# Experts' rows by indirect DMA through DRAM instead of one-hot matmuls, and a search of nine steps

## The chip, the cores and the metric

One NeuronCore of one Trainium2 chip runs the whole program. The metric is the device time of one execution in microseconds (us). The engines are TensorE (PE; PEld is its weight load), VectorE (DVE), ScalarE (ACT), GpSimd (POOL) and SyncE (SP), each with its own queue of instructions; DMAs are issued by one of them and run beside them. Semaphores order the engines.

## The reference

Two transformer layers on x of 8 × 128 tokens with 128 channels. Layer 0 is attention with rotary embedding and an MLP; layer 1 is attention with normalised heads and eight experts that each choose their 128 best tokens. The last part is what the change is about (g is a layer norm, `tok` is 1024 × 128, E = 8, k_cap = 128):

```
tok = x.reshape(-1, d)
gate = jax.nn.softmax(tok @ Wgate.T, axis=-1)
k_cap = bs // E
vals, idx = jax.lax.top_k(gate.T, k_cap)
idx_flat = idx.T.reshape(-1)
w = vals.T
g = _ln(tok[idx_flat], mlp_g, mlp_b).reshape(k_cap, E, d)
y = jnp.einsum('ked,ehd->keh', g, fc1s) + b1s
y = jax.nn.gelu(y, approximate=True)
y = jnp.einsum('keh,edh->ked', y, fc2s) + b2s
y = y * w[..., None]
tok = tok.at[idx_flat].add(y.reshape(-1, d))
```

A token can be chosen by several experts or by none.

## The kernel before

It is one block with a hand-written program for each engine; what an engine does next stands in the order of its code, and a `wait_ge` on a semaphore holds it there. All activations stay in SBUF.

*Layer 0* (0 to about 120 us) works through the 8 batches. *Layer 1's attention* is a loop of 32 turns, one for each batch and group of four heads. On TensorE `turn1(n)` runs stages of several turns together: `qk1` of turn n (L469 to L471, three matmuls for a product split in two parts), the scores of turn n−3 (`scores1`, L504), the value product of turn n (`v1_product`, L469 to L471 again, into `low`, 256 wide), values, projection, and the transposes of the probabilities (L512) and of `qkn` (L494). DVE reduces the scores to a row maximum (L912) and behind that makes `qkn` (L929) of a later turn. POOL has two instructions in a turn (L1392, L1398).

*Gate and search.* After the loop the gate's softmax is computed and transposed (L598). Each expert needs its 128th largest gate. The bits of a gate are split into two halves of 15 (L1018 to L1022), and each half is found in five steps of three bits. In a step four candidates are tried: DVE counts two (`search`, L1033), ScalarE two (`signs`, L1280), TensorE adds the counts up over partitions (L605; six more matmuls at L608 follow in every step), and DVE narrows the candidates (L1036 to L1040). Between the halves DVE links them by five operations (L1045 to L1051). Beside the search POOL normalises the tokens (`zx`, L1409), and ScalarE and POOL split them and the gates into three bf16 parts.

*Slots.* Two masks (above and equal to the threshold) are transposed (L612); matmuls rank the ties (L618 to L625), DVE picks (L1062, L1064), matmuls rank again, and DVE writes each token's slot in each expert, or 0 (L1067).

*Gather by matmul.* S[token, slot] is a one-hot matrix for each of 8 token tiles and 8 experts, 64 of them: DVE makes 48 (L1071), POOL 16 (L1426). TensorE gathers rows as zpart × S (L640), transposes S (L645) for the way back, and gathers the weights (L650). *Experts*: hidden (L659), gelu on ScalarE (L1315), out (L667), then weight and bias on DVE (`yw`, L1079) and a split in three parts. *Scatter by matmul*: for every tile 24 matmuls add the experts' rows (L676), DVE adds the residual (L1095), and SP stores the output in two halves (L282).

Of the kernel before, what the change touches and what calls it, by code (L numbers as in the profile page):

```python
# [9 lines left out]
I32 = mybir.dt.int32  # L10
ALU = mybir.AluOpType
# [3 lines left out]
P = 128  # L15
# [82 lines left out]
def program(nc, t):  # L98
    with ExitStack() as ctx:
# [64 lines left out]
        oT1 = sb("oT1", [2, 2 * NG, L])  # L164

# [29 lines left out]
        cand, cand_from, fitting = sb("cand", [TRIES // 2 + 1]), sb("cand_from", [TRIES // 2 + 1]), sb("fitting", [1])
        fits = sb("fits", [TRIES])
        masksT = sb("masksT", [2, P], BF16)
        masks = sb("masks", [2, NTE], BF16)
        tied = sb("tied", [NTE], BF16)
        chosen = sb("chosen", [NTE], BF16)  # L200
        slot1 = sb("slot1", [NTE])
        ident_b, before_b, ones_b = sb("ident_b", [P], BF16), sb("before_b", [P], BF16), sb("ones_b", [P], BF16)
        iota_b, same_b = sb("iota_b", [P], BF16), sb("same_b", [2, P], BF16)
        zpart = sb("zpart", [3, NT, C], BF16)
        gr, gpart = sb("gr", [NTE]), sb("gpart", [NTE, 3], BF16)
        weight = sb("weight", [E])
        hidE = hid[:].rearrange("p c (e s) -> p e c s", e=NG)
        bw, yw, yr = sb("bw", [E, C]), sb("yw", [2, C]), sq[:].rearrange("p (a i c) -> p a i c", a=2, i=2)
        ypart = kx[:, 0:3, :, :].rearrange("p g h l -> p g (h l)").bitcast(BF16).rearrange("p g (e c) -> p g e c", e=E)
# [20 lines left out]
        masksT_done, masks_ready, masks_done, tie_rank_ready, chosen_link, chosen_done = sem("masksT_done"), sem("masks_ready"), sem("masks_done"), sem("tie_rank_ready"), sem("chosen_link"), sem("chosen_done")  # L230
        slots_ready, slots_done, s_dve, s_pool, cast_done = sem("slots_ready"), sem("slots_done"), sem("s_dve"), sem("s_pool"), sem("cast_done")
        zx_done, zcast, zrest, gcast, grest = sem("zx_done"), sem("zcast"), sem("zrest"), sem("gcast"), sem("grest")
        gathered, xgT_done, weight_ready, weight_done, st_ready, st_done = sem("gathered"), sem("xgT_done"), sem("weight_ready"), sem("weight_done"), sem("st_ready"), sem("st_done")
        hidE_ready, hidE_done, y_ready, yw_done, scattered, final_done = sem("hidE_ready"), sem("hidE_done"), sem("y_ready"), sem("yw_done"), sem("scattered"), sem("final_done")
        signed = sem("signed")
        xT_done2, bw_done, y_parts = sem("xT_done2"), sem("bw_done"), sem("y_parts")
        y_part, y_rest = [sem("y_part0"), sem("y_part1")], [sem("y_rest0"), sem("y_rest1")]
# [24 lines left out]
        def _(sp):  # L262
# [16 lines left out]
            for i in range(2):  # L279
                sp.wait_ge(final_done, NT // 2 * (i + 1))  # L280
                half = slice(i * NT // 2, (i + 1) * NT // 2)
                sp.dma_start(t["out"][half].rearrange("b t c -> t b c"), x[:, half, :]).then_inc(s_out, 16)  # L282
            sp.wait_ge(s_out, 32)

        @block.tensor
        def _(pe):
# [313 lines left out]
            pe.wait_ge(cast_done, 1)  # L600
            for k in range(2 * STEPS):
                pe.wait_ge(counted, V_TRIES * (k + 1))
                pe.wait_ge(signed, (TRIES // 2 - V_TRIES) * (k + 1))
                for a in range(2):
                    mm = pe.matmul(bank[4][:, a * TRIES // 2:(a + 1) * TRIES // 2], same_b[:, a, :], count[:], start=True, stop=True)  # L605
# [7 lines left out]
            tr.then_inc(masks_ready, 1)  # L613
            pe.wait_ge(masks_done, 1)

            def ranks(ps, m, more):

                pe.matmul(ps[:, 0:NTE], before_b[:], m[:, 0:NTE], start=True, stop=False, skip_group_check=True)  # L618
                for i in range(1, NT):
                    mm = pe.matmul(ps[:, i * E:NTE], ones_b[:], m[:, 0:NTE - i * E], start=False, stop=(not more and i == NT - 1), skip_group_check=True)  # L620
                return mm
# [32 lines left out]
            for e in range(E + 1):  # L654
# [6 lines left out]
                if e > 0:  # L661
                    pe.wait_ge(hidE_done, NCH * e)
                    if e == 1:
                        pe.wait_ge(weight_done, 1)
# [844 lines left out]
```

## Time and profile before

| | us |
|---|---|
| median of 3 runs | 339.97 |
| lowest, highest run | 338.11, 341.59 |
| profiled execution | 338.37 |
| its span | 336.5 |
| busy PE, DVE, ACT, POOL | 284.8, 230.7, 208.5, 158.1 |

The span is what the profiler saw from first to last instruction, 1.87 us less than the execution's own time. Busy shares are means over stages that have different limits: TensorE is busy 85% of the span, but it is full only in layer 1's loop, and in the search hardly anything is full. The TensorE clock granted over the span was 0.944 of full speed in the mean.

### The profile page before, as it was taken

How to read it: one execution, taken by the hardware profiler on the slowest of the kernel's cores; microseconds unless marked ns; L12 is line 12 of the kernel's file. 1: busy time of each engine (PE TensorE's matmuls, PEld its weight loads, DVE VectorE, ACT ScalarE, POOL GpSimd, SP SyncE). 2: the span in 40 equal slices, each digit the busy share in tenths (PEclk: the TensorE clock that was granted, in tenths of full speed). 3: DMA queues.
4: the chain of work that ended last, by engine and by line, in shares of the span. 5: the costliest groups of instructions: out<-in, count | busy, mean ns of one | idle time of the engine just before them, and what ended most of it. 6: DMA issues, size and time to landing. Idle time of an engine off the chain costs nothing.

```text
span 336.5 us, 7145 instructions
## 1 busy us (share of the span) xinstructions
PE 284.8 (85%) x2445; PEld 216.2 (64%) x2445; DVE 230.7 (69%) x699; ACT 208.5 (62%) x596; POOL 158.1 (47%) x171
## 2 busy tenths in 40 slices
PE   2879899998574767899999999999999467899986
PEld 2546666666444455677778888777777233458976
DVE  4353888889557467998888888888861685911651
ACT  3036788888730726887778787877774466256600
POOL 1343334447322145776666666666631950835000
PEclk9985999999997998999999999999999757799999
DMA  7990000000000000000000000000000000000002
GB/s 244 426 418 34 4 2 2 0 3 1 3 0 2 0 0 0 1 3 2 2 0 4 0 2 0 2 4 0 2 0 3 2 0 2 1 2 2 0 2 64
DMA packets 4291, 10.41 MB, mean 31 GB/s; under 512 B 416, under 2 KB 2848, under 8 KB 3872
## 3 DMA queue, kind: packets, MB, share of 16 engines
q1 hardware_dynamic: 4256, 9.96, 7.7%
q8 instruction: 20, 0.33, 0.4%
q14 instruction: 15, 0.12, 0.1%
HBM read 9.43 MB, written 0.52 MB: 30 GB/s over the span
## 4 chain that ended last, share of the span: by engine, by line
PE 62%; DVE 16%; issue 8%; ACT 6%; POOL 5%; DMA 1%; SPq 0%; ACTq 0%; DVEq 0%
PE high L536 6%; PE low L525 5%; PE pair L504 5%; PE high L512 4%; PE high L494 4%; PE low L640 4%; PE low L469 3%; DVE neg_max L733 3%; PE high L340 3%; PE low L676 3%; POOL head_rstd L1392 2%; PE pair L329 2%; PE low L309 2%; PE high L659 2%; ACT hits L1280 2%
## 5 line engine op out<-in xcount | busy, mean ns | idle before, releaser
L1392 POOL TENSOR_TENSOR head_rstd<-head_var,minus_half 128x8 f32<-128x8 f32 x32 | 52.4, 1638 | 15.5 <-DVE head_var L923 15.5
L1398 POOL TENSOR_TENSOR prob<-prob,rinv 128x512 f32<-128x512 f32 x32 | 33.3, 1042 | 30.6 <-DVE rinv L948 30.6
L1218 ACT ACTIVATE prob<-pair,neg_max 128x128 f32<-128x128 f32 x128 | 36.4, 373 | 1.4 <-DVE neg_max L912 1.1
L1120 ACT ACTIVATE prob<-pair,neg_max 128x128 f32<-128x128 f32 x88 | 25.1, 389 | 9.2 <-DVE neg_max L733 9.2
L1232 ACT ACTIVATE oT<-low 128x256 f32<-128x256 f32 x32 | 12.4, 387 | 22.9 <-PE low L525 22.6
L912 DVE TENSOR_REDUCE neg_max<-pair 128x4 f32<-128x512 f32 x32 | 22.1, 691 | 5.8 <-PE pair L504 5.5
L494 PE MATMUL high<-const_sb,qkn 128*128 128x128 f32 x128 | 20.0, 280 | 5.9 <-DVE qkn L929 5.9
L1331 POOL TENSOR_TENSOR rope_a<-qk,const_sb 128x256 f32<-128x256 f32 x8 | 5.8, 730 | 39.7 <-DVE qk L718 39.7
L936 DVE TENSOR_SCALAR qkT<-high,cols_sb 128x256 f32<-128x256 f32 x32 | 17.4, 544 | 10.3 <-PE high L494 9.9
L504 PEld LDWEIGHTS pair<-qkT 64*128 64x128 f32 x256 | 16.8, 186 | 11.6 <-issue 11.6
L1368 POOL TENSOR_TENSOR rstd<-var_eps,minus_half 128x4 f32<-128x4 f32 (+1 forms) x5 | 5.7, 1138 | 37.6 <-DVE var_eps L779 30.0
L504 PE MATMUL pair<-qkT 64*128 64x128 f32 x256 | 22.9, 297 | 0.4 <-ACT prob L1218 0.3
L942 DVE TENSOR_REDUCE rsum<-prob 128x4 f32<-128x512 f32 x32 | 21.7, 677 | 2.2 <-ACT prob L1218 2.2
L536 PE MATMUL high<-wout_sb,oT 128*128 128x128 f32 x128 | 22.7, 300 | 0.1
L1210 ACT ACTIVATE qkT<-high,q_bias,q_gain 128x256 f32<-128x256 f32 x32 | 18.1, 566 | 6.9 <-DVE qkT L936 6.6
L917 DVE TENSOR_REDUCE sumsq<-sq 128x8 f32<-128x512 f32 x32 | 21.7, 677 | 0.0
L525 PE MATMUL low<-probT,v 128*64 128x128 f32 x256 | 21.0, 285 | 0.0
L329 PE MATMUL pair<-kx,qT 32*128 32x256 f32 x88 | 19.7, 421 | 1.4 <-ACT prob L1120 1.2
L340 PE MATMUL high<-const_sb,prob 128*128 128x128 f32 x128 | 20.2, 296 | 0.7 <-ACT probT L1126 0.7
L1226 ACT ACTIVATE probT<-high 128x512 f32<-128x512 f32 x32 | 20.2, 631 | 0.9 <-PE high L512 0.9
L536 PEld LDWEIGHTS high<-wout_sb,oT 128*128 128x128 f32 x128 | 16.7, 190 | 5.4 <-issue 5.4
L494 PEld LDWEIGHTS high<-const_sb,qkn 128*128 128x128 f32 x128 | 14.9, 143 | 7.6 <-DVE qkn L929 7.6
(256 smaller groups left out, 790.3 us busy)
## 6 DMA issues: line engine op xcount, KB each, us to landing
fc1s_sb<-in_fc1s SPq DMA_DIRECT2D x1, 2048.0 KB, 13.8
fc2s_sb<-in_fc2s SPq DMA_DIRECT2D x1, 2048.0 KB, 18.2
wqk_sb<-in_wqk SPq DMA_DIRECT2D x1, 1024.0 KB, 7.9
x_sb<-in_x SPq DMA_DIRECT2D x1, 512.0 KB, 4.2
fc_w_sb<-in_fc_w SPq DMA_DIRECT2D x2, 256.0 KB, 5.7
wv_sb<-in_wv SPq DMA_DIRECT2D x1, 512.0 KB, 8.6
wout_sb<-in_wout SPq DMA_DIRECT2D x1, 512.0 KB, 9.4
b2s_sb<-in_b2s SPq DMA_DIRECT2D x1, 512.0 KB, 18.9
```

Of the source, the lines that this page charges most:

```text
L329: mm = pe.matmul(s_ps(b, i)[:, two * 2 * L:(two + 1) * 2 * L], qT0[r, b % 2, :], kx[r, b % 2, 2 * two:2 * two + 2, :], start=True, stop=True)
L340: tr = pe.transpose(pT_ps[i % 2][:, r * L:(r + 1) * L], prob[:, i, r * L:(r + 1) * L], ident)
L494: tr = pe.transpose(tp1_ps[:, i * L:(i + 1) * L], qkn[:, i * P:(i + 1) * P], ident)
L504: mm = pe.matmul(s1_ps[odd][:, i * L:(i + 1) * L], qkT1[rows_, g, i, :], qkT1[rows_, g, 2 + i, :], start=True, stop=True)
L525: mm = pe.matmul(o1_ps[odd * HD1:(odd + 1) * HD1, i * L:(i + 1) * L], v1[:, b % 2, g, h * HD1:(h + 1) * HD1], probT[:, g % 2, h * L:(h + 1 ...
L536: mm = pe.matmul(proj1_ps[:, 0:C], oT1[:, b % 2, i, :], wout[:, i, :], start=(i == 0), stop=(i == 2 * NG - 1))
L912: dve.tensor_reduce(neg_max[:, g, :].rearrange("p (a i) -> p a i", a=2), s1_pair, AX, ALU.max, negate=True).then_inc(max1_done, 1)
L917: dve.reduce_sum(sumsq[:], sq[:].rearrange("p (h d) -> p h d", d=HD1), AX).then_inc(sumsq_done, 1)
L1120: ex = act.activation(prob[:, i, r * L:(r + 1) * L], s_ps(b, i)[:, r * L:(r + 1) * L], ACT.Exp, bias=neg_max[:, i, r:r + 1])
L1218: ex = act.activation(prob[:, g, (2 * i + a) * L:(2 * i + a + 1) * L], s1_ps[a][:, i * L:(i + 1) * L], ACT.Exp, bias=neg_max[:, g, 2 * a + ...
L1392: pool.tensor_tensor(head_rstd[:], head_var[:], minus_half[:], ALU.pow).then_inc(hrstd_done, 1)
L1398: pool.tensor_tensor(p, p, bc(rinv[:, g, :], [P, HG, L], 2), ALU.mult).then_inc(normed1, 1)
```

## The change

1. *Loop.* In `turn1` the value product moves ahead of the scores.
2. *Search.* Five candidates a step (three on DVE, two on ScalarE) and a radix of 11 find both halves in 5 + 4 = 9 steps. The low half is split off during step 0 (`save_low`), and one operation links the halves.
3. *Slots.* One matmul over both masks, on top of two that run beside, ranks sure tokens and ties together; two DVE operations make the slot.
4. *Gather by DMA.* SP stores the normalised rows and their gates to a DRAM tensor `tokens` (1024 rows of 136). All 64 one-hot matrices are made on DVE, expert by expert (`choose`). Eight matmuls of two columns turn an expert's S into the ids of its tokens (`find_ids`), DVE saves them (`save_ids`), and POOL fetches 128 rows with an indirect DMA. The rows, with the weight in a column, are transposed on TensorE (`rowsT`), and ScalarE scales them.
5. *Scatter by DMA.* POOL adds each expert's 128 weighted rows by an indirect accumulating DMA to `out`, which SP has filled with x (even experts), or to a zeroed `odd` (odd experts). Each waits for the one two before it, which has the same target. At the end POOL adds `odd` to `out` by one accumulating DMA of 512 KB. The bf16 splits, the gather and scatter matmuls, the transposes of S and the residual adds go.

```
+LOW_BITS = 13
+PHASES = (5, 4)
+STEPS = sum(PHASES)
+N_TRIES, V_TRIES = 5, 3
+RADIX = 2 * N_TRIES + 1
...
+            sp.wait_ge(zero_set, 1)
+            sp.dma_start(t["odd"].rearrange("(t p) c -> p t c", p=P), bc(zero[:], [P, NT, C], 1)).then_inc(zero_stored, 16)
+            sp.wait_ge(res1_done, B)
+            sp.dma_start(t["out"].rearrange("b t c -> t b c"), x[:]).then_inc(x_stored, 16)
+            sp.wait_ge(zx_done, NT + 1)
+            sp.dma_start(t["tokens"].rearrange("(t p) c -> p t c", p=P), zx[:]).then_inc(rows_stored, 16)
...
                 if n < NT1:
                     qk1(*group(n))
+                if n < NT1:
+                    v1_product(*group(n))
                 if 0 <= n - 3 < NT1:
                     scores1(*group(n - 3))
-                if n < NT1:
-                    v1_product(*group(n))
...
+            pe.matmul(bank[5][:, 0:2 * NTE], before_b[:], masks[:].rearrange("p a n -> p (a n)"), start=False, stop=True, skip_group_check=True).then_inc(slots_ready, 1)
+
+            def find_ids(e):
+
+                pe.wait_ge(s_done, NT * (e + 1))
+                wait(pe, ids_done, e - 1)
                 for tile in range(NT):
...
+                    mm = pe.matmul(bank[2 + e % 2][:, 0:2], S[:, tile, e, :], ids_b[:, tile, :], start=(tile == 0), stop=(tile == NT - 1))
+                mm.then_inc(ids_ready, 1)
+
+            def rowsT(e):
+                pe.wait_ge(gathered[e], 16)
+                wait(pe, xgT_done, e - 1)
+                pe.transpose((bank[4], bank[0])[e % 2][:, 0:P], xg[:, e, 0:C], ident).then_inc(xgT_ready, 1)
...
+            for e in range(NG):
+                find_ids(e)
             pe.wait_ge(s_moe, 48)
+            rowsT(0)
             for e in range(E + 1):
+                if e + NG < E:
+                    find_ids(e + NG)
+                if e + 1 < E:
+                    rowsT(e + 1)
...
+                    hidden_e(e)
                 if e > 0:
...
+                    out_e(e - 1)
...
+                    if n == 0:
+                        save_low()
...
+            dve.scalar_tensor_tensor(keys[:], key_hi[:], cand[:, 0:1], key_lo[:], ALU.subtract, ALU.add).then_inc(key_done, 1)
...
+            dve.scalar_tensor_tensor(placed[:], bank[5][:, 0:2 * NTE].rearrange("p (a n) -> p a n", a=2), 1.0, masks[:], ALU.add, ALU.mult).then_inc(placed_done, 1)
+            dve.wait_ge(placed_done, 1)
+            dve.tensor_tensor(slot1[:], placed[:, 0, :], placed[:, 1, :], ALU.add).then_inc(slots_done, 1)
...
+            choose(0)
+            for e in range(1, E):
+                choose(e)
+                save_ids(e - 1)
+            save_ids(E - 1)
+            for e in range(E):
+                dve.wait_ge(gathered[e], 16)
+                wait(dve, yw_done, e - 1)
+                dve.tensor_scalar(bw[:, e % 2, :], b2s[:, e * C:(e + 1) * C], xg[:, e, C + e:C + e + 1], None, ALU.mult).then_inc(bw_done, 1)
+                dve.wait_ge(y_ready, e + 1)
...
+            for e in range(E):
+                pool.wait_ge(ids_done, e + 1)
+                pool.indirect_dma_start(xg[:, e, :], None, token_rows, bass.IndirectOffsetOnAxis(ids[:, e:e + 1], 0)).then_inc(gathered[e], 16)
+
+            pool.wait_ge(x_stored, 16)
+            pool.wait_ge(zero_stored, 16)
+            for e in range(E):
+                pool.wait_ge(yw_done, e + 1)
+                wait(pool, added[e % 2], 16 * (e // 2))
+                pool.indirect_dma_start(sums[e % 2], bass.IndirectOffsetOnAxis(ids[:, e:e + 1], 0), yw[:, e, :], None, compute_op=ALU.add).then_inc(added[e % 2], 16)
+            for odd in range(2):
+                pool.wait_ge(added[odd], 16 * (E // 2))
+            pool.dma_start(sums[0], sums[1], accum_op=ALU.add, max_dma_last_dim=4096).then_inc(s_out, 16)
```

On TensorE a turn of the layer 1 loop has, in the kernel before, the product for queries and keys (`wqk`), the scores (`pair<-qkT`), the value product (`wv`) and the values:

```order
L469 MATMUL high<-wqk_hi,h_hi 128x512 [waits qkn_done,h_split]
L470 MATMUL high<-wqk_lo,h_hi 128x512
L471 MATMUL high<-wqk_hi,h_lo 128x512
L504 MATMUL pair<-qkT 128x128 [waits exp1_done,qT1_done]
L504 MATMUL pair<-qkT 128x128 x3
L469 MATMUL low<-wv_hi,h_hi 128x256 [waits oT1_done,v1_done]
L470 MATMUL low<-wv_lo,h_hi 128x256
L471 MATMUL low<-wv_hi,h_lo 128x256
L525 MATMUL low<-probT,v 64x128 [waits pT1_done]
```

In the changed kernel the same turn on TensorE (the lines are two further down):

```order
L471 MATMUL high<-wqk_hi,h_hi 128x512 [waits qkn_done,h_split]
L472 MATMUL high<-wqk_lo,h_hi 128x512
L473 MATMUL high<-wqk_hi,h_lo 128x512
L471 MATMUL low<-wv_hi,h_hi 128x256 [waits oT1_done,v1_done]
L472 MATMUL low<-wv_lo,h_hi 128x256
L473 MATMUL low<-wv_hi,h_lo 128x256
L506 MATMUL pair<-qkT 128x128 [waits exp1_done,qT1_done]
L506 MATMUL pair<-qkT 128x128 x3
L527 MATMUL low<-probT,v 64x128 [waits pT1_done]
```

The three value matmuls, with their wait, now stand between the query product and the scores.

On POOL the end of the program is, in the kernel before, the splits, the 16 one-hot compares and the weighted biases (`bw`):

```order
L1417 TENSOR_TENSOR pg<-gates,zpart 128x512 [waits zcast,zx_done]
L1417 TENSOR_TENSOR pg<-gates,zpart 128x512 [waits zcast]
L1417 TENSOR_TENSOR pg<-pg,zpart 128x512 [waits zrest,zcast] x2
L1419 TENSOR_TENSOR gr<-gate,gpart 128x64 [waits gcast]
L1422 TENSOR_TENSOR gr<-gr,gpart 128x64 [waits grest,gcast]
L1426 TENSOR_SCALAR S<-iota_b,slot 128x128 [waits slots_done]
L1426 TENSOR_SCALAR S<-iota_b,slot 128x128 x15
L1431 TENSOR_SCALAR bw<-b2s_sb,weight 128x128 [waits moe_loaded,weight_done]
L1431 TENSOR_SCALAR bw<-b2s_sb,weight 128x128 x7
```

In the changed kernel the end of POOL's program is the gathers (`xg<-tokens`), the scatters and the merge:

```order
L1371 COPY zx<-gate 128x8x8 [waits gate_done]
L1376 DMA xg<-tokens,ids 128x136 [waits ids_done,rows_stored]
L1376 DMA xg<-tokens,ids 128x136 [waits ids_done] x7
L1383 DMA out<-yw,ids 1024x128 [waits yw_done,zero_stored,x_stored]
L1383 DMA odd<-yw,ids 1024x128 [waits yw_done]
L1383 DMA out<-yw,ids 1024x128 [waits added_even,yw_done]
L1383 DMA odd<-yw,ids 1024x128 [waits added_odd,yw_done]
L1383 DMA out<-yw,ids 1024x128 [waits added_even,yw_done]
L1383 DMA odd<-yw,ids 1024x128 [waits added_odd,yw_done]
L1383 DMA out<-yw,ids 1024x128 [waits added_even,yw_done]
L1383 DMA odd<-yw,ids 1024x128 [waits added_odd,yw_done]
L1386 DMA out<-odd 128x1024 [waits added_odd,added_even]
```

POOL computes nothing more for the experts; it issues 17 DMAs in this order.

On TensorE the experts begin, in the kernel before, with two hidden products (`fc1s_sb`) behind the rows of four experts at once, then outputs (`fc2s_sb`) and hidden products in turn:

```order
L659 MATMUL high<-qkT,fc1s_sb 128x128 [waits xgT_done,moe_loaded]
L659 MATMUL high<-qkT,fc1s_sb 128x128 x3
L659 MATMUL high<-qkT,fc1s_sb 128x128 [waits xgT_done]
L659 MATMUL high<-qkT,fc1s_sb 128x128 x3
L667 MATMUL pair<-fc2s_sb,hid 128x128 [waits weight_done,hidE_done]
L667 MATMUL pair<-fc2s_sb,hid 128x128 x3
```

In the changed kernel the ids of later experts (`ids_b,S`) and the transposes of fetched rows (`const_sb,xg`) stand between them on TensorE:

```order
L633 MATMUL high<-const_sb,xg 128x128 [waits gathered0,moe_loaded]
L627 MATMUL pair<-ids_b,S 128x2 [waits ids_done,s_done]
L627 MATMUL pair<-ids_b,S 128x2 x7
L633 MATMUL low<-const_sb,xg 128x128 [waits gathered1]
L639 MATMUL high<-xgT,fc1s_sb 128x128 [waits xgT_done]
L639 MATMUL high<-xgT,fc1s_sb 128x128 x3
L627 MATMUL pair<-ids_b,S 128x2 [waits ids_done,s_done]
L627 MATMUL pair<-ids_b,S 128x2 x7
L633 MATMUL high<-const_sb,xg 128x128 [waits xgT_done,gathered2]
L639 MATMUL high<-xgT,fc1s_sb 128x128 [waits xgT_done]
L639 MATMUL high<-xgT,fc1s_sb 128x128 x3
L646 MATMUL high<-fc2s_sb,hid 128x128 [waits hidE_done]
```

The first hidden product now waits for the fetched rows of the first two experts, and the ids of experts 4 to 7 stand behind gathers.

## Rows read from the trace of the kernel before

**Rows 1.** Windows: us; PE, PEld, DVE, ACT, POOL busy (count); PEclk, DMA share, GB/s.

```profile
146.60:246.60 100.00, 99.64 (x856) 78.85 (x857) 85.09 (x199) 80.64 (x231) 66.39 (x50) 1.00 0.01 2
264.50:283.90 19.40, 13.49 (x80) 7.51 (x80) 13.89 (x85) 13.07 (x50) 10.10 (x13) 0.56 0.00 1
283.90:286.94 3.04, 1.43 (x29) 0.88 (x26) 1.34 (x7) 0.92 (x2) 0.00 (x0) 1.00 0.00 0
286.94:305.50 18.56, 17.36 (x176) 10.68 (x176) 8.55 (x49) 8.92 (x10) 10.54 (x16) 0.91 0.00 1
305.50:321.70 16.20, 15.44 (x138) 15.07 (x139) 7.61 (x39) 9.65 (x33) 4.68 (x8) 1.00 0.01 2
321.70:336.50 14.80, 10.86 (x186) 10.17 (x183) 4.22 (x20) 0.00 (x0) 0.00 (x0) 0.99 0.13 37
```

**Rows 2.** Timeline of the loop's start-up, PE and DVE: start us, us, instruction.

```profile
133.30 0.69 DVE L912 TENSOR_REDUCE neg_max<-pair 128x4 f32<-128x512 f32 x1 [0.21 <-PE pair L504]
133.99 0.66 DVE L929 TENSOR_TENSOR qkn<-high,head_rstd 128x512 f32<-128x512 f32 x1
134.71 0.66 PE L494 MATMUL high<-const_sb,qkn 128*128 128x128 f32 x4 [0.91 <-DVE qkn L929]
...
135.99 0.71 PE L504 MATMUL pair<-qkT 64*128 64x128 f32 x8
136.64 0.39 PE L469 MATMUL low<-wv_hi,h_hi 128*128 128x256 f32 x1
137.10 0.60 PE L512 MATMUL high<-const_sb,prob 128*128 128x128 f32 x4
...
148.08 0.67 DVE L929 TENSOR_TENSOR qkn<-high,head_rstd 128x512 f32<-128x512 f32 x1
```

**Rows 3.** Timeline of search and slots.

```profile
273.49 1.07 DVE L1045 TENSOR_SCALAR above<-key_hi,cand 128x128 f32<-128x128 f32 x1
...
275.58 0.35 DVE L1033 TENSOR_SCALAR_CACHE_REDUCE hits<-keys,const_sb 128x128 bf16<-128x128 f32 x1
...
280.57 0.40 ACT L1280 ACTIVATE hits<-keys,cand 128x128 bf16<-128x128 f32 x1 [0.59 <-DVE cand L1040]
...
281.60 0.19 PE L605 MATMUL high<-count,same_b 128*128 128x4 bf16 x2 [0.17 <-ACT hits L1280]
...
282.24 0.35 DVE L1033 TENSOR_SCALAR_CACHE_REDUCE hits<-keys,cand 128x128 bf16<-128x128 f32 x1
...
285.70 0.22 DVE L1062 SCALAR_TENSOR_TENSOR tied<-high,masks 128x64 bf16<-128x64 f32 x1 [0.78 <-PE high L625]
...
286.68 0.23 DVE L1067 SCALAR_TENSOR_TENSOR slot<-high,chosen 128x64 f32<-128x64 f32 x1 [0.53 <-PE high L620]
```

**Rows 4.** One-hot compares: by source line (min/median/max ns, when), then DVE's timeline.

```profile
L1071 DVE TENSOR_SCALAR S<-iota_b,slot x48: 239/265/368, 286.9 to 295.1; 128x128 bf16<-128x128 bf16 x48
L1426 POOL TENSOR_SCALAR S<-iota_b,slot x16: 598/702/706, 287.0 to 296.9; 128x128 bf16<-128x128 bf16 x16
...
286.94 8.40 DVE L1071 TENSOR_SCALAR S<-iota_b,slot 128x128 bf16<-128x128 bf16 x48
```

**Rows 5.** Busy time by stage, as in the first group, early in the gather.

```profile
289.00:292.00 3.00, 3.00 (x14) 1.61 (x13) 3.00 (x20) 1.01 (x1) 3.00 (x6) 0.51 0.01 3
```

**Rows 6.** DMA issues: transfer, queue, count, KB each, us to landing.

```profile
x_sb<-in_x SPq DMA_DIRECT2D x1, 512.0 KB, 4.2
out<-x_sb SPq DMA_DIRECT2D x2, 256.0 KB, 3.0
cols_sb<-in_cols SPq DMA_DIRECT2D x1, 33.5 KB, 3.9
```

**Rows 7.** Timeline of three POOL instructions.

```profile
79.92 2.36 POOL L1371 TENSOR_TENSOR fg<-gates,rows_sb 128x1024 f32<-128x1024 f32 x1
...
83.35 0.20 POOL L1376 MEMSET ones_b<- 128x128 bf16 x1
...
98.64 1.01 POOL L1368 TENSOR_TENSOR rstd<-var_eps,minus_half 128x4 f32<-128x4 f32 x1 [11.28 <-DVE var_eps L779]
```

More of the change, by code:

```diff
@@ L278, in _ @@
             sp.dma_start(b2s[:], t["b2s"].partition_broadcast(P)).then_inc(s_moe, 16)
[L279 to L283, printed above, removed]
+            sp.wait_ge(zero_set, 1)
[4 more added lines that the diff above has]
+            sp.dma_start(t["tokens"].rearrange("(t p) c -> p t c", p=P), zx[:]).then_inc(rows_stored, 16)
+            sp.wait_ge(zero_stored, 16)
+            sp.wait_ge(x_stored, 16)
+            sp.wait_ge(s_out, 16)
         @block.tensor
@@ L613, in _ @@
             tr.then_inc(masks_ready, 1)
+            R = slice(0, NTE)
+            pe.matmul(bank[5][:, 0:2 * NTE], in_tile[R, 0:1].broadcast_to([NTE, P]), prior_b[R, :, :].rearrange("p a n -> p (a n)"), start=True, stop=False, skip_group_check=True)
+            pe.matmul(bank[5][:, NTE:2 * NTE], in_tile[R, 1:2].broadcast_to([NTE, P]), prior_b[R, 0, :], start=False, stop=False, skip_group_check=True)
             pe.wait_ge(masks_done, 1)
[L616 to L621, printed above, removed]
@@ new lines, in rowsT, with hidden_e @@
+            def rowsT(e):
+                pe.wait_ge(gathered[e], 16)
+                wait(pe, xgT_done, e - 1)
+                pe.transpose((bank[4], bank[0])[e % 2][:, 0:P], xg[:, e, 0:C], ident).then_inc(xgT_ready, 1)
+            def hidden_e(e):
+                pe.wait_ge(xgT_done, e + 1)
+                wait(pe, hidE_done, NCH * (e - 1))
+                for c in range(NCH):
+                    mm = pe.matmul(bank[5 + e % 2][:, c * CAP:(c + 1) * CAP], fc1s[:, e, c * P:(c + 1) * P], xgT[:, e % 2, :], start=True, stop=True)
+                mm.then_inc(hidE_ready, 1)
@@ L1451, in constants @@
     put("same", same.reshape(P, 2 * P))
-    tries = np.zeros((P, STEPS, TRIES // 2 + 1))
-    for step in range(STEPS):
-        for i in range(TRIES // 2):
-            tries[:, step, i + 1] = (2 * i + 1 + (np.arange(P) >= P // 2)) * TRIES ** (STEPS - 1 - step)
+    tries = np.zeros((P, STEPS, N_TRIES + 1))
+    for phase, steps in enumerate(PHASES):
+        for step in range(steps):
+            n = sum(PHASES[:phase]) + step
+            for i in range(N_TRIES):
+                tries[:, n, i + 1] = (2 * i + 1 + (np.arange(P) >= P // 2)) * RADIX ** (steps - 1 - step)
     tries[:, :, V_TRIES + 1:] -= 0.5
+    tries[:, 0:PHASES[0], :] *= 2 ** LOW_BITS
+    put("ids", np.stack([np.tile(np.arange(P)[:, None], (1, B)), np.tile(np.arange(B) * P, (P, 1))], 2).reshape(P, -1))
     put("tries", tries.reshape(P, -1))
-    at_most = np.full((2, TRIES // 2), B * L - CAP + 0.5)
+    at_most = np.full((2, N_TRIES), B * L - CAP + 0.5)
     at_most[:, V_TRIES:] = B * L - 2 * CAP + 1
-    put("fit_at", np.tile(at_most.reshape(1, TRIES), (P, 1)))
+    put("fit_at", np.tile(at_most.reshape(1, 2 * N_TRIES), (P, 1)))
     return c
```

280 lines of the change are left out of this document (88 added, 192 removed).

## The prediction

> **What bounds the kernel now.** I read the busy time by stage first, then the order of start-up and search in time, then the one-hot compares and the DMA issues. In the attention loop TensorE is full: 99.64 of 100 us, and POOL's 50 instructions there, two in each turn, make 25 turns of 4.0 us [rows 1]. Nothing off TensorE can shorten that stretch. After 264.5 us four stages follow one another, and each waits for the last of the one before: the search (19.40), masks and slots (3.04), gather (18.56), experts (16.20) and scatter with the stores (14.80) [rows 1]. From the first one-hot compare at 286.94 to the span's end at 336.5 it is 49.6 us; this tail is what the change rebuilds. Its three TensorE stages are busy 17.36 of 18.56, 15.44 of 16.20 and 10.86 of 14.80 us [rows 1], so before, TensorE sets the tail. The profiled execution took 338.37 us (span 336.5 and 1.87 around it); the median of the three runs is 1.6 higher, at 339.97. Sums are against 338.37.
>
> **The loop: v1 ahead of the scores.** In start-up the bound is not TensorE but a circle of waits. Scores release the row maximum (133.30), behind it DVE makes qkn (133.99), that releases its transposes (134.71), and the next scores start at 135.99 [rows 2]. From qkn to qkn four turns take 148.08 − 133.99 = 14.09, so 3.52 a turn, less than the 4.0 of the full loop. The value product now stands inside this circle: its three matmuls hold TensorE from 136.64 to 137.10, 0.46 us [rows 2]. The circle becomes about 4.0 a turn, which the full turns already take. So the full turns cost nothing, their cover being TensorE's own work, and about six start-up turns pay 0.46 each: **+2.9**. Bounds: 0, if the work that start-up turns push into the loop is done earlier instead, and +4 if eight turns pay.
>
> **Search: nine steps for ten.** A step is 282.24 − 280.57 = 1.67 us, counted by the start of its readings [rows 3]. The step's matmuls at 281.60 come 1.03 after that start and are released by ScalarE's second reading [rows 3]; ScalarE keeps two. DVE goes from two tries to three, 3 × 0.35 = 1.05 at most by the 0.35 of one at 275.58 [rows 3], which is as long. So a step stays near 1.68. The link between the two halves falls from 275.58 − 273.49 = 2.09 (five DVE operations) to one, 0.35. Of the four operations that prepare the key, two move behind the first step's tries; what that saves ahead of the search and what it adds in step 0 I let cancel. New: 9 × 1.68 + 0.35 = 15.5 for 19.40: **−3.9**. Bounds: −0.7 if the third try lengthens every step by its whole 0.35 (9 × 0.35 = 3.2 dearer), and −4.3 if the moved operations are hidden. The casts of POOL and ScalarE that go lay beside the search and are worth nothing.
>
> **Masks and slots.** One matmul replaces two rounds of them. Between the ties at 285.70 and the slots at 286.68 lay 0.98 us of add, second round and wait [rows 3]. It goes, and one more DVE add of some 0.2 comes: **−0.8**, bounds −0.4 and −1.2.
>
> **The tail.** I count from the first one-hot compare.
> - *Choice and ids.* 48 compares took 8.40 us on DVE, 0.175 each [rows 4]; eight make an expert: 1.4, with 0.2 for saving its ids 1.6 a piece. ids(0) come at 3.1, since its eight matmuls and the next eight compares lie between; ids(1) at 4.7. POOL's 16 compares go.
> - *Issue on POOL.* No indirect DMA is in the trace. POOL's shortest instruction takes 0.20 us, its longest 2.36, and one that does 128 rows of four elements 1.01 [rows 7]. An issue makes 128 addresses, so I take the last as nearest: 1.2, with bounds 0.2 and 2.4.
> - *Landing.* From issue to landing 256 KB took 3.0, 33.5 KB in small rows 3.9, 512 KB 4.2 [rows 6]. For a gather of 128 rows of 544 bytes I take 3.0, for a scatter that also reads its target 3.3; bounds 2.4 (an estimate, 0.6 under the shortest row for its fewer bytes) and 3.9.
> - *First experts.* gather(1) lands at 4.7 + 1.2 + 3.0 = 8.9. Then five half experts stand ahead of find_ids(7) on TensorE. A half took 16.20 / 16 = 1.0 at a granted clock of 1.00 [rows 1]. From 289 to 292 TensorE ran at 0.51, that is at 1.2 of its 2.4 GHz [rows 5]; as the new tail leaves it idle more than the old, I count the first four halves double: 9.2 with a transpose. find_ids(7), the last ids and the first weighted row on DVE add 1.2: the first weighted rows are ready at 19.3, scatter(0) issues at 19.6. DVE's whole queue of bias and weighting stands behind the last save, so this delay is everybody's.
> - *Scatters.* Each waits for the one two before it, so there are four rounds in either of two chains: 4 × (1.2 + 3.3) = 18.0, and 1.3 for the odd chain, which starts later: 38.9. TensorE's remaining experts (eleven halves, 11 us) lie under the 18.
> - *Merge.* 512 KB from DRAM to DRAM with an add: the 512 KB row is 4.2, three times it is 12.6; I take 1.2 + 5.8 = 7.0, nearer the row.
>
> That ends at **45.9** for 49.6: **−3.7**. What is hidden: the three new stores on SP (zeros, x, token rows) land at about 268 by a row of 4.2, and the first gather issues near 285, so 15 us of search and choice cover them. POOL's new setup (a fill, a copy, two products) fits in the 11.28 idle us ahead of 98.64 [rows 7].
>
> Sum: 338.37 + 2.9 − 3.9 − 0.8 − 3.7 = 332.9. I forecast **333**.
>
> One rule speaks to the dearest term. The rows, all of SyncE's queue, give 3.0 us for 256 KB and 3.9 for 33.5 KB [rows 6]. The Trainium skill's page "DMA: Bandwidth & Descriptors", section "Anatomy of one DMA — SWDGE (gpsimd) path", puts a DMA that GpSimd issues at about 2.0 us plus bytes over 436e3. By that rule a scatter's 64 KB costs 2.2 us and the sum is about 322, rival 1's; the rows are longer than it in each case (2.6 for 256 KB), and my sum follows them.
>
> **Rivals.**
> 1. *Cheap DMAs.* At an issue of 0.2 and a landing of 2.4 a round is 2.6, and the experts set the pace instead: gather(1) lands 1.6 earlier, the fifth half is done at 16.5, eleven more end at 27.5, the last weighted row comes 1.2 later, then 2.6 and a merge of 4.4 (the 512 KB row and 0.2): 35.7. With the loop, search and slots together at −1.8 the sum is 338.37 − 1.8 − 13.9 = 322.7. For it: POOL's short instructions are 0.20 [rows 7]. Against: no landing in rows 6 is under 3.0.
> 2. *POOL's queue decides (slower).* All 16 indirect DMAs go through POOL one by one. At an issue of 2.4 and a landing of 3.9 a round is 6.3, the merge 9.0. The eight gathers occupy POOL until 3.1 + 8 × 2.4 = 22.3, when scatter(0) can issue; 22.4 + 25.2 + 2.4 + 9.0 = 59.0, which is 9.4 over the old tail: 338.37 − 1.8 + 9.4 = 346.0. With my other terms unchanged the change loses from 19.6 + 4r + 1.3 + 7.0 = 51.4 on, a round r of 5.9. For it: POOL is the slowest engine per element in all its work here (2.36 for 1024 elements a partition), and 3.9 was seen for a transfer of many small rows [rows 6, 7]. Against: its 1.01 row.
> 3. *DVE keeps POOL from issuing.* If the compares on DVE hold up POOL's issuing, the gathers start when DVE first pauses. That is after choose(5), since save(4) waits for find_ids(4), which stands behind the transpose of expert 0's rows on TensorE: 6 × 1.4 + 4 × 0.2 = 9.2. gather(1) then lands at 9.2 + 2 × 1.2 + 3.0 = 14.6 instead of 8.9, +5.7: 338.6, no change. POOL's compare beside DVE's takes 702 ns in the median and 598 at the least [rows 4], so sharing cost it 17%, and it was never shut out. The Trainium skill's page "SBUF — State Buffer", box "The 'DVE blocks DMA' trap", says that DVE operations in a two-port mode keep GpSimd from writing descriptors; by that rule this rival's 338.6 would be the result.
> 4. *The loop costs nothing*, as its filler work only moves: 330.0. I keep this inside the forecast's range.
>
> **How the numbers follow.** Forecast 0.42 (its own range 327 to 338), rival 2 0.30, rival 1 0.15, rival 3 0.13. About 1% is what a measurement of this kernel tells from no change, so the bounds are 336.6 and 343.4. Faster: 0.37 of the forecast, all of rival 1, 0.01 of rival 3: 0.53. Same: 0.05 of the forecast, 0.09 of rival 3 and 0.06 of rival 2's milder forms: 0.20. Slower: 0.24 of rival 2 and 0.03 of rival 3, whose +5.7 can be more: 0.27. The range of 322 to 350 takes in rival 1's and rival 2's centres and the bounds of issue and landing; under 0.2 is left out, rounds over 7 us above all.
>
> **What would show it.** In the changed profile: qkn to qkn in start-up near 4.0 instead of 3.52; nine search steps of 1.67 to 1.70 and one link operation; slots about 2.2 after the last step; gathers issuing 1.6 us apart and POOL's time for each near 1.2; scatters in four rounds of 4.5; the merge 7 us. I am wrong if the scatter rounds are under 3 or over 6 us, if the gathers wait for DVE to pause, if a search step is 1.9 or more, or if the merge passes 10.

## The result

The changed kernel takes 325.56 us (median of 4 runs, 322.74 to 328.34) where the kernel before takes 339.97: a ratio of 0.955, 95% interval 0.946 to 0.964. It is faster, by 14.4 us where the prediction had 7.0, so about twice as much. The profiled execution took 322.74 with a span of 320.9; against the profiled execution of before (338.37, span 336.5) that is 15.6 less. The run of 328.34 had a granted clock of 0.903, for 0.914 to 0.924 in the others; the ratio leaves it out, and stages are compared from their own starts. The difference divides by stage as follows, each stage from the first instruction that waits for the one before it:

| stage | before | after | measured | predicted |
|---|---|---|---|---|
| to the first operation on the transposed gates | 263.48 | 260.59 | −2.9 | +2.9 |
| keys and search | 20.4 | 16.2 | −4.2 | −3.9 |
| masks and slots | 3.04 | 2.15 | −0.9 | −0.8 |
| tail, from the first one-hot compare | 49.6 | 41.9 | −7.6 | −3.7 |

Two terms came out close to what was measured, one has the wrong sign, and one has half the measured size. The windows of the changed kernel by stage (us; busy PE, PEld, DVE, ACT, POOL with their counts; granted clock, DMA share, GB/s):

```profile
146.60:246.60 100.00, 99.19 (x893) 83.64 (x891) 87.38 (x208) 85.62 (x242) 69.02 (x52) 1.00 0.01 2
261.18:276.82 15.64, 9.95 (x72) 6.00 (x72) 13.14 (x93) 8.69 (x37) 5.51 (x8) 0.78 0.12 36
276.82:278.97 2.15, 0.77 (x8) 0.27 (x5) 1.36 (x8) 0.72 (x2) 0.00 (x0) 0.97 0.03 8
278.97:295.60 16.63, 11.04 (x114) 10.36 (x115) 12.23 (x73) 5.48 (x17) 6.99 (x8) 0.59 0.12 31
295.60:306.62 11.02, 10.29 (x88) 9.75 (x87) 4.56 (x15) 7.01 (x24) 8.77 (x6) 1.00 0.28 30
306.62:320.90 14.28, 0.00 (x0) 0.00 (x0) 0.00 (x1) 0.00 (x0) 5.59 (x4) 0.60 0.41 55
```

Read the first line beside the loop's line in [rows 1]. TensorE is as full as before (99.19 for 99.64 of 100), yet it got through 893 matmul records for 856. The same kinds of matmuls in nearly the same mix take less of TensorE's time: "busy" had hidden a cost.

Where it was is seen in the loop's timeline of the changed kernel, one full turn on TensorE and, above it, two start-up turns by the instruction that makes qkn:

```profile
135.12 0.66 DVE L912 TENSOR_TENSOR qkn<-high,head_rstd 128x512 f32<-128x512 f32 x1
...
138.93 0.66 DVE L912 TENSOR_TENSOR qkn<-low,head_rstd 128x512 f32<-128x512 f32 x1
...
201.80 0.40 PE L473 MATMUL low<-wqk_hi,h_lo 128*128 128x512 f32 x1
202.03 0.28 PE L471 MATMUL low<-wv_hi,h_hi 128*128 128x256 f32 x1
202.15 0.27 PE L472 MATMUL low<-wv_lo,h_hi 128*128 128x256 f32 x1
202.26 0.28 PE L473 MATMUL low<-wv_hi,h_lo 128*128 128x256 f32 x1
202.47 0.72 PE L506 MATMUL pair<-qkT 64*128 64x128 f32 x8
...
206.29 0.72 PE L506 MATMUL pair<-qkT 64*128 64x128 f32 x8
```

From scores to scores a full turn is 206.29 − 202.47 = 3.82, and over 20 turns it is 3.80 in most, for 4.00 before. A start-up turn is 138.93 − 135.12 = 3.81, for 3.52 [rows 2]. The value product, now right behind the query product, holds TensorE from 202.03 to 202.47 and its first matmul takes 0.28. In the kernel before it took 0.39, and only the first one, which the groups by line and shape show (count, busy us, mean ns). Before, in 160 to 240 us:

```profile
L469 PE MATMUL low<-wv_hi,h_hi 128*128 128x256 f32 x20 | 7.7, 386 | 0.0
L470 PE MATMUL low<-wv_lo,h_hi 128*128 128x256 f32 x19 | 5.3, 280 | 0.0
```

After, the same stretch:

```profile
L471 PE MATMUL low<-wv_hi,h_hi 128*128 128x256 f32 x21 | 5.9, 279 | 0.0
L472 PE MATMUL low<-wv_lo,h_hi 128*128 128x256 f32 x21 | 5.8, 277 | 0.0
```

So 107 ns went there. The starts say the same: the second value matmul started 0.22 after the first, and now starts 0.12 after it. Another 0.1 went behind the query product: its last matmul was followed by the scores 0.33 later, and is now followed by the value product 0.23 later. The timeline of before, for one full turn:

```profile
202.72 0.40 PE L471 MATMUL low<-wqk_hi,h_lo 128*128 128x512 f32 x1
203.05 0.71 PE L504 MATMUL pair<-qkT 64*128 64x128 f32 x8
203.70 0.39 PE L469 MATMUL low<-wv_hi,h_hi 128*128 128x256 f32 x1
203.92 0.28 PE L470 MATMUL low<-wv_lo,h_hi 128*128 128x256 f32 x1
```

From the first qkn to the last scores the loop takes 3.3 us less: 23 full turns give back 4.6 and the turn behind them 0.55, and start-up costs 1.9. The table has 2.9 because the loop began 0.4 later.

The search and the slots in the changed kernel's timeline:

```profile
269.77 0.35 DVE L1034 SCALAR_TENSOR_TENSOR keys<-key_hi,cand,key_lo 128x128 f32<-128x128 f32 x1
270.16 0.35 DVE L1020 TENSOR_SCALAR_CACHE_REDUCE hits<-keys,const_sb 128x128 bf16<-128x128 f32 x1
...
273.49 0.35 DVE L1020 TENSOR_SCALAR_CACHE_REDUCE hits<-keys,cand 128x128 bf16<-128x128 f32 x1
...
275.16 0.35 DVE L1020 TENSOR_SCALAR_CACHE_REDUCE hits<-keys,cand 128x128 bf16<-128x128 f32 x1
...
276.82 0.34 DVE L1039 TENSOR_SCALAR_CACHE_REDUCE masksT<-keys,cand 64x128 bf16<-64x128 f32 x1
```

A step is 275.16 − 273.49 = 1.67, with three tries on DVE instead of two, and the link is one operation of 0.35, as predicted.

The tail, on POOL (first and later gathers, scatters of one target, merge) and on the engines it waits for:

```profile
281.57 0.22 DVE L1056 TENSOR_SCALAR ids<-pair 128x1 uint32<-128x1 f32 x1
...
282.70 1.25 POOL L1376 DMA_INDIRECT xg<-tokens,ids  x1 [16.01 <-DVE ids L1056]
...
284.25 0.98 POOL L1376 DMA_INDIRECT xg<-tokens,ids  x1 [0.30 <-issue]
...
287.06 1.91 PE L639 MATMUL high<-xgT,fc1s_sb 128*128 128x128 f32 x8
...
289.34 1.39 DVE L1052 TENSOR_SCALAR S<-iota_b,slot 128x128 bf16<-128x128 bf16 x8
289.69 0.94 POOL L1376 DMA_INDIRECT xg<-tokens,ids  x1 [0.68 <-DVE ids L1056]
...
292.94 1.06 PE L639 MATMUL high<-xgT,fc1s_sb 128*128 128x128 f32 x8
...
294.72 0.34 PE L627 MATMUL pair<-ids_b,S 128*128 128x2 bf16 x8
...
295.10 0.22 DVE L1056 TENSOR_SCALAR ids<-pair 128x1 uint32<-128x1 f32 x1 [1.91 <-PE pair L627]
...
295.60 0.94 POOL L1376 DMA_INDIRECT xg<-tokens,ids  x1 [1.19 <-DVE ids L1056]
...
296.88 1.64 POOL L1383 DMA_INDIRECT out<-yw,ids  x1 [0.35 <-DVE yw L1069]
...
300.96 1.55 POOL L1383 DMA_INDIRECT out<-yw,ids  x1 [0.58 <-issue]
...
314.62 0.94 POOL L1386 DMA_DIRECT2D out<-odd  x1 [2.23 <-DMA odd<-yw,ids]
```

and its DMAs, us from issue to landing:

```profile
xg<-tokens,ids POOLq DMA_INDIRECT x8, 2.5
out<-yw,ids POOLq DMA_INDIRECT x4, 3.3
out<-odd POOLq DMA_DIRECT2D x1, 512.0 KB, 5.3
```

The reader sees the order that was predicted: gathers, five half experts, the last ids behind them (294.72), the first scatter (296.88, which is 17.9 us from the first compare at 278.97), rounds of 300.96 − 296.88 = 4.08, the merge. Nearly every interval is shorter than the sum had it; a scatter's issue, 1.55 to 1.64, is longer than its 1.2. One thing stands on POOL that the sum did not have: the last gather (295.60), which is issued between the last ids and the first scatter. Landing counts from the start of the issue, not its end: gather(0) was issued at 282.70, which held POOL for 1.25, and its rows were transposed at 285.65, 2.95 after the start.

### The profile page after: what moved, and what is told of

The parts are those of the page before. It is cut to its first block, busy times and chain, and to the rows that moved or that the text cites. A ratio compares the mean times of both kernels' runs of the same rounds, so it can differ in the third digit from the quotient of the medians.

```text
span 320.9 us, 6480 instructions
## 1 busy us (share of the span) xinstructions
PE 253.4 (79%) x2120; PEld 200.3 (62%) x2120; DVE 224.9 (70%) x689; ACT 198.9 (62%) x581; POOL 159.9 (50%) x163
## 4 chain that ended last, share of the span: by engine, by line
PE 59%; DVE 18%; issue 10%; ACT 4%; POOL 3%; DMA 3%; SPq 0%; POOLq 0%; ACTq 0%; DVEq 0%
PE high L538 6%; PE pair L506 6%; PE low L527 5%; PE high L496 5%; PE high L514 4%; PE high L342 3%; DVE neg_max L716 3%; PE high L639 3%; DVE hits L1020 3%; PE pair L331 2%; PE low L311 2%; PE low L473 2%; PE low L471 2%; PE low L472 2%; POOL head_rstd L1352 2%
## 5 line engine op out<-in xcount | busy, mean ns | idle before, releaser
L342 PE MATMUL high<-const_sb,prob 128*128 128x128 f32 x128 | 20.2, 296 | 0.7 <-ACT probT L1100 0.7
L331 PE MATMUL pair<-kx,qT 32*128 32x256 f32 x88 | 19.6, 423 | 1.5 <-ACT prob L1094 1.3
L496 PEld LDWEIGHTS high<-const_sb,qkn 128*128 128x128 f32 x128 | 13.9, 143 | 10.2 <-DVE qkn L912 9.7
L514 PE MATMUL high<-const_sb,prob 128*128 128x128 f32 x128 | 19.3, 274 | 0.1
## 6 DMA issues: line engine op xcount, KB each, us to landing
fc1s_sb<-in_fc1s SPq DMA_DIRECT2D x1, 2048.0 KB, 14.4
```

The source lines that it names most:

```text
L331: mm = pe.matmul(s_ps(b, i)[:, two * 2 * L:(two + 1) * 2 * L], qT0[r, b % 2, :], kx[r, b % 2, 2 * two:2 * two + 2, :], start=True, stop=True)
L342: tr = pe.transpose(pT_ps[i % 2][:, r * L:(r + 1) * L], prob[:, i, r * L:(r + 1) * L], ident)
L496: tr = pe.transpose(tp1_ps[:, i * L:(i + 1) * L], qkn[:, i * P:(i + 1) * P], ident)
L514: tr = pe.transpose(pT1_ps[:, i * L:(i + 1) * L], prob[:, g, i * L:(i + 1) * L], ident)
```

## The experiments

The theories. *A*: TensorE pays about 0.1 us where a split product begins and 0.1 where it ends, among the plain fp32 matmuls (in the code the split products read float32r tiles, the others float32); two neighbours pay it once. *B*: the shorter turn comes from work that left other engines. *C*: it comes from standing ahead of the scores. For the tail, *S*: the chain of scatters ends last; *P*: the experts' pace on TensorE does; *K*: the half clock early in the tail sets when it begins.

**Scores back ahead of the value product**, in the changed kernel:

```
                 if n < NT1:
                     qk1(*group(n))
+                if 0 <= n - 3 < NT1:
+                    scores1(*group(n - 3))
                 if n < NT1:
                     v1_product(*group(n))
-                if 0 <= n - 3 < NT1:
-                    scores1(*group(n - 3))
```

> The changed kernel with the scores back ahead of the value product; all else as changed. Theory A (TensorE pays about 0.1 us each time it goes between the split products and the plain fp32 matmuls, and the value product next to the query product saves two of these in a turn): full turns go from 3.80 back to 4.00, start-up turns from 3.81 to 3.47, and the time rises by 23 x 0.20 less 6 x 0.33, with the last turns some 2.9 us: 328.5. The first value matmul takes 0.39 again, not 0.28. Theory B (the shorter turn comes from work that left POOL and ScalarE or from elsewhere in the changed kernel): turns stay 3.80, 325.6.

Measured: 328.05 (326.24 to 329.85), ratio to the kernel before 0.967 (0.958 to 0.975). Full turns 4.00, start-up turns 3.46, the first value matmul 385 ns. The turns show that A holds and B falls: the order alone sets the turn. The runs overlap with the changed kernel's, so the time alone would not show it.

**The kernel before with the value product ahead of the scores**, and nothing else (the opposite edit in its `turn1`):

> The kernel before with the value product moved ahead of the scores alone. Theory A: full turns 3.80, start-up turns 3.81, 2.9 us less: 337.1. Theory B: full turns stay 4.00 and start-up turns rise to 3.81: 2 us more, 342.

Measured: 335.68 (333.93 to 338.98), ratio 0.989 (0.982 to 0.997). Full turns 3.80, start-up turns 3.81, first value matmul 280 ns. A holds; this edit alone makes the kernel before faster by about 1%, some 4 us where the sum of turns gives 2.9.

**Scores, query product, value product**, in the changed kernel:

```
+                if 0 <= n - 3 < NT1:
+                    scores1(*group(n - 3))
                 if n < NT1:
                     qk1(*group(n))
                 if n < NT1:
                     v1_product(*group(n))
-                if 0 <= n - 3 < NT1:
-                    scores1(*group(n - 3))
```

> The changed kernel with the order scores, query product, value product in a turn. Theory A: the two split products are still neighbours, so full turns stay 3.80; scores follow the transposes of qkn at once, so the start-up circle gets shorter by the query and value products (1.2 of 3.81) until DVE with some 3.4 a turn ends last; eight turns gain up to 0.4 each: about 323. Theory C (the gain of full turns comes from standing ahead of the scores, not from the neighbour): full turns 4.00 again, about 329.

Measured: 332.81 (332.11 to 333.56), ratio 0.982 (0.977 to 0.987). The first value matmul takes 278 ns although the scores now stand ahead of both products, so C falls as the reason of the price. But the time I had expected of A is wrong by 10 us. Turns take 4.14 to 4.22 from scores to scores, because the scores now come right behind the transposes of qkn and must wait for the exponentials of the scores before them:

```profile
202.51 1.14 ACT L1192 ACTIVATE prob<-pair,neg_max 128x128 f32<-128x128 f32 x4
...
203.32 0.60 PE L496 MATMUL high<-const_sb,qkn 128*128 128x128 f32 x4
...
203.85 0.71 PE L506 MATMUL pair<-qkT 64*128 64x128 f32 x8
```

The exponentials end at 203.65 and the scores start at 203.85. In the changed kernel's order 1.2 us of products cover that wait. The neighbour saves 0.2 in a turn, and the place ahead of the scores keeps it.

**The projection between query product and value product**:

```
                     qk1(*group(n))
+                if 0 <= n - O_LAG - 1:
+                    proj1(*group(n - O_LAG - 1))
                 if n < NT1:
                     v1_product(*group(n))
...
-                if 0 <= n - O_LAG - 1:
-                    proj1(*group(n - O_LAG - 1))
```

> The changed kernel with the output projection of an earlier group (four fp32 matmuls) between query product and value product, both still ahead of the scores. Theory A: two more changes of kind, full turns 4.00, first value matmul 0.39, about 330 with start-up turns longer by the projection. Theory C: full turns 3.80, first value matmul 0.28, about 326.

Measured: 350.12 (two runs), ratio 1.034 (1.027 to 1.041). Inconclusive on the time, since turns take 4.25 with one of 5.96 in each batch, from new waits: the transposes of qkn wait 0.2 to 0.3 for it, and once in a batch the projection waits 1.46 for ScalarE's `hT` (L1144). The price itself shows: 364 ns for the first value matmul, 282 for the next. Behind the query product the projection follows after the usual 0.24, so the 0.1 at the end of a run is not paid ahead of every fp32 matmul. Theory A thus holds for the beginning of a run; at the end it is shown ahead of the scores only. What in the hardware makes either was not tried and stays open.

**The ids of experts 5 to 7 earlier on TensorE**, in the changed kernel:

```
             for e in range(E + 1):
-                if e + NG < E:
-                    find_ids(e + NG)
+                if e == 0:
+                    find_ids(4)
+                if e == 1:
+                    find_ids(5)
+                    find_ids(6)
...
                     hidden_e(e)
+                if e == 1:
+                    find_ids(7)
                 if e > 0:
```

> The changed kernel with the ids of experts 5 to 7 found earlier on TensorE (6 with 5, 7 behind the second hidden product). In the changed kernel the last ids were saved at 295.10 and scatter(0) issued at 296.88, though the first expert's output was there at 292.6. Theory S (the chain of scatters, 4.0 us for two experts, ends last, so its start is what counts): scatter(0) near 293.8, everything behind it 2.8 earlier, 322.8. Theory P (the experts' pace on TensorE, 1.9 each, ends last): the last scatter moves by at most 0.5, 325.1.

Measured: 322.78 (321.50 to 326.11), ratio 0.952 (0.941 to 0.962). From the first compare (280.68) to scatter(0) 14.7 us for 17.9, to the end 39.0 for 41.9. What the start of the scatters gains, the end gains: S, not P. It has the lowest median of all; that it beats the changed kernel rests on the 2.9 us within the profiles, as the runs overlap.

**Filler on TensorE**, so that it isn't idle between slots and fetched rows:

```
+            filler(12)
             for e in range(NG):
                 find_ids(e)
+                filler(8)
```

> The changed kernel with 44 matmuls that nobody reads on TensorE between the slots and the fetched rows, where it was idle and its granted clock fell from 1.00 to 0.50 at 279. Theory K (the fall costs what the half clock takes from the first three halves of experts, 3 x 0.85): clock 1.00 through 279 to 293, first outputs 2.5 earlier, scatter(0) 2.5 earlier, 323.1. Against it: the clock falls in spite of them, and they only hold up the ids: 326 to 328.

Measured: 327.93 (327.06 to 330.73), ratio 0.963 (0.955 to 0.971). Scatter(0) came 18.4 us after the first compare, no earlier than without. The clock was 1.00 from 287 to 295 and fell to 0.50 again at 297, after TensorE had waited 1.35 us for a gather that took 4.0 to land. So this run did not tell whether K holds.

**Both edits**, with the last ids behind the first output, and **both with the ids of expert 6 moved back as well**:

> Both edits, with the last ids behind the first output. Theories S and K together: scatter(0) near 291.5 for 296.88; then the scatters' chain would end 5.4 earlier and the experts' pace allows it (the last weighted rows come near 303.8): 320.2. If the experts' pace ends last, 322.

> The matmuls nobody reads as before, with the ids of expert 6 behind the second hidden product and those of 7 behind the first output, so that TensorE no longer waits for DVE's one-hot compares ahead of it. If the full clock is worth anything once that wait is gone: from the first one-hot compare to scatter(0) 13.3 us (17.9 in the changed kernel, 14.7 with the ids early, 14.6 with both), the end 1.3 earlier than with the ids early: 321.5. If DVE's choosing (8 x 1.43 from the first compare, then two ids and the first weighting) sets scatter(0) anyway: 14.5, 322.8.

Measured: 326.54 (323.99 to 328.74) and 323.65 (323.05 to 326.21), ratios 0.959 (0.949 to 0.970) and 0.951 (0.942 to 0.959). In both the clock was full from the first compare to scatter(0). In the second of them, for just that stretch:

```profile
281.90:296.60 14.70, 11.91 (x147) 9.97 (x146) 12.56 (x75) 4.82 (x15) 7.94 (x8) 1.00 0.15 35
```

With the ids early and no filler, the same stretch had half clock for most of its length:

```profile
280.70:295.40 14.70, 8.97 (x104) 8.38 (x105) 12.65 (x75) 4.25 (x13) 7.93 (x8) 0.65 0.15 35
```

Both took 14.7 us, and the end came 39.7 and 39.0 after the first compare, so K falls for these orders. With the ids early, the last ids wait for DVE's choosing (eight times 1.43 is 11.4), and POOL then issues gather(6), gather(7) and scatter(0) one behind the other, at 292.92, 294.17 and 295.42. With the filler the last ids stand behind the first output and are saved at 294.83, 1.5 after DVE's choosing ends; gather(7) and scatter(0) follow at 295.39 and 296.64. In the changed kernel itself, where the last ids stand behind five half experts, the clock may still count; that was not separated.

**Four targets for the scatters**, on top of the early ids:

```
-                wait(pool, added[e % 2], 16 * (e // 2))
-                pool.indirect_dma_start(sums[e % 2], ...
+                wait(pool, added[e % 4], 16 * (e // 4))
+                pool.indirect_dma_start(sums[e % 4], ...
```

> The kernel with the ids early, and four targets for the scatters instead of two; the two added ones are filled with zeros at the start and never merged, so the output leaves out what experts 2, 3, 6 and 7 add. If the wait for the scatter two before it sets the pace (4.0 us a round, 2.0 a scatter): scatters now go out behind the experts, 1.9 apart with the last issue at 307.6 in the other kernel's times instead of 309.5, 1.9 us earlier: 320.9. If POOL's own issuing sets it (1.55 and 0.30 between two): 1.85 apart, 1.0 earlier, 321.8. If scatters get longer when three are under way: no gain, 322.8.

Measured: 323.65 (two runs), ratio 0.949 (0.939 to 0.959). The scatters' rows on POOL, first, second and last of eight:

```profile
299.22 1.64 POOL L1389 DMA_INDIRECT out<-yw,ids  x1 [0.55 <-issue]
...
301.17 1.55 POOL L1389 DMA_INDIRECT odd<-yw,ids  x1 [0.30 <-issue]
...
312.30 1.55 POOL L1389 DMA_INDIRECT odd<-yw,ids  x1 [0.31 <-issue]
```

Seven intervals take 13.08, so 1.87 each: 1.55 of issuing and 0.30 before the next. With two targets it was 14.12 (295.42 to 309.54), 2.02 each. The wait for the same target costs 0.15 a scatter; POOL's own queue is the pace behind it. The 1.0 us shows in the profile only in part (38.5 from first compare to end for 39.0, with scatter(0) 0.3 later and a merge 0.2 longer) and is too small for the runs.

**The changed kernel's loop, search and slots with the tail of the kernel before** (one-hot S on DVE and POOL, gather and scatter by matmul, the three-part splits):

> The changed kernel's loop, search and slots with the gather, experts and scatter of the kernel before (one-hot matmuls, no indirect DMA). From the traces the tail went from 49.6 to 41.9 us, so this kernel should take 7.7 more than the changed one: 333.3, and 338.4 less loop and search, 330.5 by the profiled executions. If the search or loop give less without the DMA tail, or the clock in the old tail suffers from the shorter search: 335 or more.

Measured: 336.17 (332.20 to 338.75, 10 runs), ratio 0.986 (0.981 to 0.992), so 10.6 more than the changed kernel; the expectation's second case came true. The search takes 17.16 (267.17 to 284.33) for 15.64, though its code is the same: the splits are back beside it. One step takes 2.46 (272.36 to 274.82) for 1.67: ScalarE's cast at 272.45 holds its readings back to 272.99, and two small DVE operations run longer beside POOL. The other dear place is the link between the halves:

```profile
276.30 1.18 POOL L1414 TENSOR_TENSOR pg<-pg,zpart 128x512 f32<-128x512 f32 x1 [0.42 <-ACT zpart L1280]
276.50 1.13 DVE L1045 SCALAR_TENSOR_TENSOR keys<-key_hi,cand,key_lo 128x128 f32<-128x128 f32 x1
```

The operation that took 0.35 with POOL idle takes 1.13 and ends 0.15 after POOL's subtraction. The kernel before has the same pair: the link operation at 273.49, 1.07 long, ends 0.08 behind POOL's subtraction [rows 3]:

```profile
273.30 1.18 POOL L1417 TENSOR_TENSOR pg<-pg,zpart 128x512 f32<-128x512 f32 x1 [0.42 <-ACT zpart L1288]
```

Of the 10.6 some 1.5 are thus the search's. The tail takes 50.4 in this profile (286.47 to 336.9), 8.5 more than the changed kernel's 41.9. That is 0.9 over the 7.6 of the table; the old tail's first 3 us ran here at a granted clock of 0.50, for 0.76 in the kernel before.

## Why the prediction was wrong

**The step that failed** is "the full turns cost nothing, their cover being TensorE's own work, and about six start-up turns pay 0.46 each: +2.9". Its start-up half is right in kind: the product went into the circle, and turns rose from 3.52 to 3.81. The size was 0.3 rather than 0.46, since of the 0.44 that the value product still takes there, 0.1 was saved behind the query product. The other half is wrong. I read 99.64 of 100 us busy as a floor that only fewer matmuls could lower. TensorE's time for the same matmuls depends on what stands beside them, and each of 23 full turns gave back 0.20, where the prediction put them at nothing. The opposite edits show it in both kernels. The row that would have told it was in the trace of before: 386 ns for the first value matmul and 280 for the second, of the same shape.

**The tail** was right in its order and its end, and too long in nearly every duration. From the first compare: scatter(0) 19.6 predicted, 17.9 measured; from there to the merge's issue 19.3 and 17.7; merge 7.0 and 6.3. That is 4.0 us together. The first mistake is an addition: I put 1.2 of issue and 3.0 or 3.3 of landing one after the other, but the profile's landing counts from the issue's start, as gather(0) shows. The rounds of 4.0 are 3.3 and 0.7 until POOL issues the next. Then gathers land in 2.5 where I chose 3.0 with 2.4 as the bound, and three half experts ran at the slow clock, not four (1.91 at 287.06, 1.06 from 292.94 on). Against these stands 0.7 that the sum lacked: from the last ids' matmuls to scatter(0) it took 2.2 and not 1.5, since gather(7) is issued first. The issue itself was sized well: 0.95 for a gather and 1.55 for a scatter around the 1.2.

**Right**: the search step of 1.67 with three tries and the link of 0.35, masks and slots, the covers of the three stores. One reason under it was wrong all the same: "the casts of POOL and ScalarE that go ... are worth nothing". Beside the nine-step search they cost 1.5 us. Beside the ten-step one they cost much the same: one step took 2.31 (269.51 to 271.82), and the first of the five link operations took 1.07 beside POOL. The −3.9 held this gain without naming it, since it set nine clean steps against the whole 19.40.

**The rivals.** Cheap DMAs gave 322.7, near the profiled 322.74, but by luck and not for its reason: rounds are 4.0, not 2.6, and 5.8 us of the difference came from the loop's sign. POOL's queue comes near to deciding: without the wait for the same target a scatter takes 1.87, so 3.7 a round, far from the 5.9 from which the change would lose. Rival 4 missed the loop as well, which gained instead of costing nothing. The rule of 2.0 us plus bytes over 436e3 (the Trainium skill, page "DMA: Bandwidth & Descriptors", section "Anatomy of one DMA — SWDGE (gpsimd) path") gives an estimate of 2.2 for both kinds and of 3.2 for the merge. Measured were 2.5 for gathers, 3.3 for scatters that add, and 5.3 for the merge. The rule is near for a plain gather and low for DMAs that add in DRAM. DVE did not keep POOL from issuing: the gather at 289.69 was issued in 0.94 us in the midst of DVE's compares, as fast as the one at 293.46 with DVE waiting. (Gather(0) came 0.9 after its ids were saved, where later ones came 0.3 after; why, stays open.) For these compares the trap of the Trainium skill's page "SBUF — State Buffer" (box "The 'DVE blocks DMA' trap") did not spring; whether they run in the two-port mode that it names, the trace does not tell. The same page of the Trainium skill (section "SBUF: two separate sides") tells of a lock between GpSimd and a DVE operation that runs in a two-port mode or has two SBUF inputs: whoever starts first holds the shared port for its whole instruction. The two link operations fit it roughly, each ending just after POOL's subtraction (0.15 and 0.08), though sooner than the 0.35 that the one takes with POOL idle.

## What to carry to other kernels

A busy engine need not be at its floor. Compare the mean of the first instruction of a run with its neighbours of the same shape before calling a stage bound, and put matmuls of a kind side by side where no wait needs them apart. In a chain of DMAs count the landing from the issue's start, and look for what holds the first one back: the last ids, found behind five half experts, cost 2.9 us, more than a faster clock or more targets gave. Work that leaves an engine off the path is worth something where it slows an instruction on the path.

## What the runs showed of the hardware that was not expected

- The first matmul of the value product took 364 to 386 ns behind plain fp32 matmuls and 278 to 280 behind the query product; the next ones of its shape took 277 to 284.
- An indirect DMA of 128 rows held POOL for 0.95 us as a gather and 1.55 as an adding scatter (the first of each 1.25 and 1.64), with 0.30 before the next.
- A DVE operation of 0.35 us beside a POOL subtraction took 1.13.
- The clock before the loop varied between executions of the same code. From 100 to 120 us it was 0.91 in the profile of the changed kernel and 0.57 in that of the filler kernel, and the first qkn of the loop came at 124.05 and 129.30.

The two lines (windows of the changed kernel, then of the filler kernel):

```profile
100.00:120.00 20.00, 13.50 (x75) 10.52 (x75) 12.87 (x45) 7.61 (x13) 4.56 (x5) 0.91 0.00 1
```

```profile
100.00:120.00 20.00, 14.22 (x45) 9.36 (x45) 9.89 (x38) 5.59 (x11) 5.67 (x6) 0.57 0.00 1
```
